# Handing a state sweep over to a convolution: a split zr, two transfer queues and y between the first pairs

## The edit

VectorE takes the statistics of group 15 ahead of carrying the states of group 13, and forms zr of batches 2 and 3 of group 15, where ScalarE formed all four. SyncE issues only two of the four transfers of group 15, and ScalarE issues the other two. The load of the last Toeplitz slot comes behind group 15's transfers. TensorE computes the states of group 15 ahead of the y of group 13, the y of group 14 behind pair 0 and that of group 15 behind pair 1; VectorE adds them behind the adds of the pairs 0 and 1.

```diff
@@ exchange, on SyncE
                 sp.wait_ge(zh_done, k + 1)
-                for rows, q in ((top, 0), (bot, 1)):
+                if k == G - 1:
+                    sp.wait_ge(zh_half, 1)
+                for rows, q in ((top, 0), (bot, 1))[:1 if k == G - 1 else 2]:
                     for half, tokens in enumerate((top, bot)):
                         sp.dma_start(zh[rows, half, k * B * CH:(k + 1) * B * CH], zr[tokens, k % 2, q, :, :].rearrange("p b c -> p (b c)")) \
                             .then_inc(zh_in[k % 2], 16)
@@ SyncE, the loop over the groups
-                if TOEP_FROM <= k < TOEP_FROM + SLOTS:
+                if TOEP_FROM <= k < TOEP_FROM + SLOTS - 1:
                     load_toep(k - TOEP_FROM)
+            load_toep(SLOTS - 1)
@@ zh_of, on ScalarE
-                for b in range(B):
+                for b in range(B // 2 if k == G - 1 else B):
@@ ScalarE, end of the sweep
             half_states_of(G - 3, 1)
+            zh_of(G - 1, 1)
+            act.wait_ge(zh_done, G)
+            act.wait_ge(zh_half, 1)
+            for half, tokens in enumerate((top, bot)):
+                act.dma_start(zh[bot, half, (G - 1) * B * CH:G * B * CH], zr[tokens, 1, 1, :, :].rearrange("p b c -> p (b c)")).then_inc(zh_in[1], 16)
             half_states_of(G - 2, 0)
-            zh_of(G - 1, 1)
             half_states_of(G - 1, 1)
@@ VectorE, end of the sweep
+            def half_of_zr(k, par):
+
+                v.wait_ge(nmr_both, k + 3)
+                v.wait_ge(z_mm, k - 1)
+                v.wait_ge(zh_in[par], 64 * (k // 2))
+                for b in range(B // 2, B):
+                    last = v.tensor_scalar(zr[:, par, :, b, :], by_half(h[:, k, b, :]), rstd[:, par, 1, b:b + 1], nmr[:, par, 1, b:b + 1],
+                                           ALU.mult, ALU.add)
+                last.then_inc(zh_half, 1)
+
+            statistics_of(G - 1, 1)
             carry(G - 3, 1)
-            statistics_of(G - 1, 1)
+            shifts_of(G - 1, 1)
+            half_of_zr(G - 1, 1)
             times_mix(G - 3, 1)
-            shifts_of(G - 1, 1)
             add_y(G - 4)
             carry(G - 2, 0)
             times_mix(G - 2, 0)
             add_y(G - 3)
             v.wait_ge(carried, G - 1)
             times_mix(G - 1, 1)
-            add_y(G - 2)
@@ VectorE, the adds of the pairs
             v.wait_ge(p_added, P_GROUPS)
-            v.wait_ge(y_added, G - 1)
+            v.wait_ge(y_added, G - 2)
             for pair in range(PAIRS - 1):
                 for n in (2 * pair, 2 * pair + 1):
                     add_conv(n, slice(0, G))
-                if pair == 0:
-                    v.wait_ge(conv_added, 2)
-                    add_y(G - 1)
-                    v.wait_ge(y_added, G)
+                if pair < 2:
+                    v.wait_ge(conv_added, 2 * pair + 2)
+                    add_y(G - 2 + pair)
+                    v.wait_ge(y_added, G - 1 + pair)
@@ TensorE
                 pe.wait_ge(zh_done, k + 1)
+                if k == G - 1:
+                    pe.wait_ge(zh_half, 1)
@@
-            for t in range(G):
+            for t in range(G - 1):
                 step(t, t % 2)
+            states_of(G - 1, 1)
+            y_of(G - 3, 1)
@@
-            y_of(G - 2, (G - 2) % 2)
             pe.wait_ge(carried, G - 1)
             pe.wait_ge(st_done, G - 1)
             for par in range(2):
                 pe.wait_ge(zh_in[par], 64 * (G // 2))
             convolve(0)
+            y_of(G - 2, (G - 2) % 2)
+            pe.wait_ge(y_mul, G)
+            convolve(1)
             y_of(G - 1, (G - 1) % 2)
-            convolve(1)
             transpose_weights(0)
             pe.wait_ge(y_added, G)
```

More of the change, by code:

```diff
@@ L206, in adaln_block @@
         zh_in = [sem("zh_in0"), sem("zh_in1")]
+        zh_half = sem("zh_half")
         xr_in, stored = [sem("xr_in0"), sem("xr_in1")], sem("stored")
```

## What the kernel has to compute

```python
h = _layernorm(x, axis=-1) * (1 + ca) + sa
# _L0_attn_ref(h):
h = _layernorm(x, norm1_w, norm1_b)
K = mix @ exp(-(tau * dt)[:, None] * t[None, :])      # 64 decays, mixed into 256 channels
h2 = causal convolution of h with K along t, plus D * h
x = x + h2
g = _layernorm(x, norm2_w, norm2_b)
g = gelu(g @ fc1_w.T + fc1_b) @ fc2_w.T + fc2_b       # returns x + g
# then
x = x + ga * (...)
h = _layernorm(x, axis=-1) * (1 + cb) + sb
x = x + gb * tanh(((h @ w0) @ w1) @ w2 + bias)
```

## Where the time went without the edit

| what | value |
|---|---|
| time, median of 3 (lowest to highest) | 631.62 us (629.98 to 632.06) |
| the profiled execution's own time | 629.79 us |
| its span | 628.1 us |
| PE busy | 572.5 us (91%) |
| DVE busy | 513.0 us (82%) |
| ACT busy | 338.9 us (54%) |
| POOL busy | 303.3 us (48%) |
| chain that ended last | PE 74%, POOL 10%, DVE 7%, ACT 4% |

### One profiled run, no edit

How to read it: one execution, slowest core, us unless ns; L and a number is a source line. 1 busy time by engine, 2 the same in 40 slices (tenths; PEclk the granted TensorE clock), 3 DMA queues, 4 the chain that set the end, 5 groups by cost and what they waited for, 6 DMA issues and landing times.

```text
span 628.1 us, 11804 instructions
## 1 busy us (share of the span) xinstructions
PE 572.5 (91%) x4378; PEld 511.5 (81%) x4378; DVE 513.0 (82%) x764; ACT 338.9 (54%) x630; POOL 303.3 (48%) x189
## 2 busy tenths in 40 slices
PE   6687777689789999999999999999999999999973
PEld 3565665478779899998999999899999989999873
DVE  4779999978686988888798888978878798888764
ACT  3499998721153547355463644647365463735433
POOL 4799899877930432425243242523324243232523
PEclk9999899999989999999999999999999999999996
DMA  6679986766320002102020210202022020210202
GB/s 196 189 186 249 209 233 137 178 170 176 112 70 1 0 2 68 36 33 67 0 67 0 67 56 10 67 0 67 7 60 67 0 67 0 67 38 31 68 1 67
DMA packets 58566, 48.95 MB, mean 78 GB/s; under 512 B 22283, under 2 KB 53160, under 8 KB 58536
## 3 DMA queue, kind: packets, MB, share of 16 engines
q1 hardware_dynamic: 58224, 48.53, 28.5%
q10 hardware_dynamic: 312, 0.01, 0.0%
HBM read 27.54 MB, written 12.60 MB: 64 GB/s over the span
## 4 chain that ended last, share of the span: by engine, by line
PE 74%; POOL 10%; DVE 7%; issue 4%; ACT 4%; DMA 0%; SPq 0%; POOLq 0%; ACTq 0%; DVEq 0%
PE ps L1165 41%; PE ps L1342 29%; POOL z L554 4%; PE ps L1318 4%; POOL h L570 4%; ACT z L655 1%; POOL rstd L564 1%; ACT zr L679 1%; DVE ps L829 1%; ACT fT L759 0%; DVE hid_lo L1029 0%; DVE bn L829 0%; DVE s L1095 0%; POOL tb L611 0%; DVE ym L874 0%
## 5 line engine op out<-in xcount | busy, mean ns | idle before, releaser
L754 ACT ACTIVATE gel<-ps,fc1b_c 128x512 f32<-128x512 f32 x128 | 87.8, 686 | 188.0 <-PE ps L1165 140.9
L1342 PE MATMUL ps<-fc_hi,hid_hi 128*128 128x256 f32 x512 | 145.7, 285 | 0.2 <-DVE hid_lo L1029 0.2
L1342 PE MATMUL ps<-fc_hi,hid_lo 128*128 128x256 f32 x512 | 144.8, 283 | 0.0
L1342 PE MATMUL ps<-fc_lo,hid_hi 128*128 128x256 f32 x512 | 144.6, 282 | 0.0
L604 POOL TENSOR_TENSOR xr<-s,xr 128x1024 f32<-128x1024 f32 (+1 forms) x17 | 38.7, 2278 | 183.5 <-DVE s L1097 183.5
L1029 DVE TENSOR_TENSOR hid_lo<-gel,hid_hi 128x512 fp32r<-128x512 f32 x128 | 114.1, 891 | 4.4
L1165 PE MATMUL ps<-g_hi,fc_hi 128*128 128x512 f32 x256 | 102.0, 398 | 1.2 <-DVE g_lo L1029 1.2
L1342 PEld LDWEIGHTS ps<-fc_hi,hid_hi 128*128 128x128 f32 x512 | 97.7, 191 | 4.0 <-DVE hid_lo L1029 0.7
L1165 PE MATMUL ps<-g_lo,fc_hi 128*128 128x512 f32 x256 | 100.6, 393 | 0.0
L1342 PEld LDWEIGHTS ps<-fc_lo,hid_hi 128*128 128x128 f32 x512 | 97.8, 191 | 3.2
L1165 PE MATMUL ps<-g_hi,fc_lo 128*128 128x512 f32 x256 | 99.9, 390 | 0.0
(11 more groups left out here) (148 smaller groups left out, 1168.1 us busy)
## 6 DMA issues: line engine op xcount, KB each, us to landing
h<-in_L_attn_x_dram SPq DMA_DIRECT2D x16, 512.0 KB, 4.5
zh<-zr SPq DMA_DIRECT2D x64, 128.0 KB, 2.4
xr<-in_L_attn_x_dram SPq DMA_DIRECT2D x16, 512.0 KB, 4.6
out_dram<-tb SPq DMA_DIRECT2D x15, 512.0 KB, 3.2
toep_d<-kpad SPq DMA_DIRECT2D x16, 256.0 KB, 4.8
toep<-toep_d SPq DMA_DIRECT2D x16, 256.0 KB, 4.0
w_raw<-in_L_attn_fc_w_dram SPq DMA_DIRECT2D x8, 256.0 KB, 4.4
wm<-in_L_wmod_dram SPq DMA_DIRECT2D x1, 1024.0 KB, 12.5
```

What stands on the lines that cost most here:

```text
L754: act.activation(gel[:, m % 2, :], f1[:, m % 2, :], ACT.Gelu, bias=fc1b_c[:, m:m + 1]).then_inc(gelu_done, 1)
L1342: last = pe.matmul(by_batch(acc)[:, b, :], g[:, ring, b * P:(b + 1) * P], w[:, m, :], start=m == 0 and n == 0 and b % 2 == 0, stop=m == MB ...
```

## Measured

The kernel now needs 0.83% more time.

The changed kernel takes 636.16 us (median of 10 runs, 634.26 to 637.91) against 631.54 us (median of 10, 628.75 to 635.54). The ratio is 1.0083 with a 95% interval of 1.0061 to 1.0106: slower by 0.8%. The two medians are 4.6 us apart; the ratio, which is not just that of the medians, makes it 5.2 us. 632.2 us had been predicted, with a range from 630.3 to 634.2.

The account below looks back on a forecast made before the run. Bound: the chain through ScalarE's zr of group 15, its transfers and TensorE's convolution pairs. Pair 0 gains 2.6 us, but exposed y and serial adds put pair 2 near 139.7 against 139.01, 0.6 us later: 632.2 us, range 630.3 to 634.2.

Parts of the forecast that it names:

- the term for VectorE's half of zr: End of sweep: ScalarE's half of group 15's zr takes 1.04 instead of 2.08 us, transfers issued from 126.0; VectorE's half unpriced.
- The statistics: End of sweep: group 15's statistics, needing h ready at 121.9 us, move about 0.7 us forward.
- GpSimd's table adds: Before VectorE's first convolution add: four adds, 9.33 us, ending at 134.5 us before and near 133.9 after.
- the forecast led from their end to the third pair: From 133.9 us: convolution adds 1.28, y add 1.21, y of group 15 2.0, its add 1.22; pair 2 near 139.7.
- the forecast's 130.05: Start of the convolution: pair 0 starts at about 130.05 us, 2.6 us earlier than 132.64.
- the front's gain is given back by an exposed y and a serial add: First convolution pairs: y of group 14, 1.89 us, loses its cover and pair 2 needs all y added; 0.6 us later.
- The transfers were forecast to land before TensorE needs them: End of sweep: group 15's transfers land near 129 us, before TensorE has finished y of group 13.
- The way to slower that was named: VectorE's zr runs long and GpSimd's late adds add their whole 1.7 us, for 634.2 us; chance of slower 0.13.

## Looking back

### Why the prediction was wrong

**The main cause.** Half of zr of group 15 was given to VectorE at a moment when GpSimd was running four adds of some 2.34 us each, and in these runs the two engines did not do this at once. Each of VectorE's two operations lasted until about the end of a GpSimd add: 4.57 us for both, where they take 0.73 us when GpSimd is held idle. Put alone into the kernel before, this half of zr gives a ratio of 1.0085, about that of the whole change (1.0083); taken out of the change, by giving all of zr to ScalarE, the ratio is 1.0015, and with GpSimd's adds behind it 1.0019.

The Trainium skill's page "SBUF — State Buffer", section "Who interferes with whom", states the rule: VectorE and GpSimd share one pair of SBUF ports, a tensor_scalar can take it in a mode that uses two ports, and whoever comes first holds it for its whole instruction. The runs agree, with VectorE as the one that came second: 0.41 us for one operation when GpSimd was idle and 2.2 to 2.4 us beside it. Which mode the operation ran in no run shows.

**The step that failed** is the term for VectorE's half of zr. It was taken as short: the transfers were to be issued from 126.0 us, and zr, ym and add on VectorE were to let TensorE start y of group 13 near 128.0 and the first pair at 130.05. No row was given for it, as no row of before had such an operation. ScalarE's two transfers were issued at 129.48, y of group 13 started at 133.04 and the first pair at 135.97. The trace of the kernel before does show the mechanism, in the MLP, with operations that are like it in reading and writing only SBUF:

```profile
203.95 2.44 POOL L604 TENSOR_TENSOR xr<-s,xr 128x1024 f32<-128x1024 f32 x1 [14.99 <-DVE s L1097]
...
204.18 2.77 DVE L1029 TENSOR_TENSOR hid_lo<-gel,hid_hi 128x512 fp32r<-128x512 f32 x1
```

The subtraction took 2.77 us, begun 0.23 us into a GpSimd operation, where the median of the 128 of its kind is 0.69 us. A cast at 244.49 us, which reads one tensor as the zr operation does, took 1.21 us against a median of 0.43, and ended 0.28 us behind the GpSimd operation beside it.

**A second term was missing: the clock.** While TensorE waited 4.39 us for zr, its granted clock fell from 1.00 to 0.50, and the next two groups of matmuls took 3.75 and 3.00 us instead of some 1.9 each. When 16 matmul calls whose result nobody reads filled that wait, they took 1.96 and 1.97 us, and the third convolution pair started 2.0 us earlier. The Trainium skill's page "TensorE: Matmul & The Clock Gate", section "What's actually happening", has the same two levels, 1.2 GHz for an idle engine and 2.4 GHz for a busy one. The time was not clearly shorter in that run (635.53 us, ratio 1.0081 to the kernel before). In its trace, stretches of the convolution in which TensorE stands without a wait that shows had grown from 1.56 to 3.19 us. So the clock's share of the pairs' delay is shown, and its share of the final time is not.

**The parts of the delay.** The third pair started 6.1 us later than in the kernel before, counted from h of group 15. With all of zr on ScalarE and TensorE kept busy it started 1.4 us later: this is the new order's own price. VectorE's slow zr, with TensorE kept busy, adds 2.7 us, and the clock the other 2.0.

**What held, and what did not.** The statistics moved 0.66 us forward, as forecast at 0.7. GpSimd's table adds ended at 133.93, as forecast near 133.9. But the forecast led from their end to the third pair (two convolution adds, a y add, y of group 15 and its add), and in the changed kernel this was not the path: VectorE's first convolution add started at 138.35, 4.4 us after the table adds, because zr had held up TensorE and the y before it. Where the zr operations were quick, with GpSimd's adds held back behind them, the first pair started 8.4 us after h was ready, near the 8.1 us that the forecast's 130.05 comes to. The claim that the front's gain is given back by an exposed y and a serial add held in kind: with all of zr on ScalarE and TensorE kept busy, the first pair started 1.4 us sooner after h was ready, but the third pair started 1.4 us later than in the kernel before; 0.6 had been forecast. The transfers were forecast to land before TensorE needs them. In the changed kernel they did, but only because TensorE came so late: in the two runs in which the first pair came early it waited 0.43 and 0.62 us for them.

**The way to slower that was named** was a long zr on VectorE together with GpSimd's late adds, for 634.2 us (its own terms, 0.6 and 1.7 us on top of 631.62, make 633.9). The zr was the right suspect. It was priced through GpSimd's adds only, and not through TensorE, which waits for zr directly.

**What stays open.** What the longer stretches without a visible wait on TensorE are was not tried.

### What to carry to other kernels

Before moving work from ScalarE to VectorE, see in the timeline what GpSimd does in those microseconds: beside a GpSimd operation a VectorE operation such as this one, from SBUF to SBUF, can last as long as the rest of that operation, here 2.2 to 2.4 us for 0.4 us of work. If the move is worth it, hold GpSimd back for it, at the price of what waits for GpSimd. And a wait of TensorE costs more than its length if the granted clock falls in it: look at the durations of the matmuls right behind it.

### What the runs showed of the hardware

- VectorE's two waits cost GpSimd nothing: its four adds took 9.37 us beside them, 9.33 us in the kernel before. The two operations ended at 127.05 and 129.40 us, each within 0.2 us of the end of a GpSimd add: one got through at each boundary.
- Not every VectorE operation is held up. The multiplication by the mix and the add of y, which read PSUM, each took 1.21 us beside the third table add of the changed kernel, as in the kernel before. Two statistics operations that read and write SBUF took 1.33 us together in the kernel before (at 259.42 us), inside a GpSimd operation of 2.50 us.
- In the change with all of zr on ScalarE, TensorE was busy up to a wait of 1.86 us and again behind it, and the granted clock, still 1.00 from 127 to 128 us, was 0.50 by 129. With waits of 0.88 us and 0.29 us at the same place it stayed at 1.00.
- With 16 more matmul calls in TensorE's program, whose result nobody reads, the stretches without a visible wait, 30 to 45 us later, were 1.6 us longer; with 7 calls 0.4 us. Each is from one trace, and the cause is not known.
